# Identity signalled alone, bias scaling, gate rows and output weight splits moved, position loads spread over four batches

**Profile.** The page is one execution under the profiler, slowest core; times in us unless marked ns, Lnnn a source line. Parts: engine busy times, 40 slices in busy tenths (PEclk is TensorE's granted clock), DMA queues, the critical chain, the costliest instruction groups (busy, mean ns, idle before and its releaser), DMA issues. The chain is left out here.

```text
span 2055.3 us, 79486 instructions
## 1 busy us (share of the span) xinstructions
PE 1966.7 (96%) x33472; PEld 967.3 (47%) x33472; DVE 1708.9 (83%) x2218; ACT 1191.0 (58%) x3119; POOL 1027.9 (50%) x1339
## 2 busy tenths in 40 slices
PE   6996999999999999999999999999993899999998
PEld 4563444444444444444444444444442576666775
DVE  5684899999999999999999999999993777777774
ACT  3564666666666666666666666666661444544444
POOL 2333677777777777777777777777760000000000
PEclk9998999999999999999999999999996899999999
DMA  5678231223212412133122321232004122333220
GB/s 161 215 245 215 36 58 23 50 45 49 50 24 50 65 29 50 23 61 59 23 50 40 54 50 23 50 58 36 4 13 138 51 80 81 92 92 83 74 83 24
DMA packets 307116, 139.30 MB, mean 68 GB/s; under 512 B 210160, under 2 KB 294768, under 8 KB 306704
## 3 DMA queue, kind: packets, MB, share of 16 engines
q1 hardware_dynamic: 289368, 117.19, 26.4%
q10 hardware_dynamic: 17464, 17.81, 2.7%
HBM read 90.88 MB, written 44.07 MB: 66 GB/s over the span
## 5 line engine op out<-in xcount | busy, mean ns | idle before, releaser
L782 PE MATMUL s_ps<-e_shift,stat_e 128*32 128x512 f16 x12288 | 847.9, 381 | 0.0
L745 DVE TENSOR_REDUCE neg_max<-s_ps 128x2 f32<-128x1024 f32 x512 | 626.0, 1223 | 122.1 <-PE s_ps L798 122.1
L710 ACT ACTIVATE probs<-s_ps,shift 128x512 f32<-128x512 f32 x1024 | 694.1, 682 | 48.8 <-ACT shift L706 1.9
L678 POOL TENSOR_TENSOR stat_k<-q_rep,mask_b 128x128 f16<-128x128 f16 x1024 | 478.6, 499 | 386.2 <-PE s_ps L798 385.0
L751 DVE STREAM_TRANSPOSE pt<-probs 128x1024 f32<-128x1024 f32 x513 | 633.1, 1234 | 0.7 <-ACT probs L710 0.7
L782 PEld LDWEIGHTS s_ps<-e_shift,stat_e 128*32 128x32 f16 x12288 | 280.3, 96 | 436.2 <-issue 209.2
L682 POOL TENSOR_TENSOR stat_e<-q_shift,mask_r 128x1024 f16<-128x1024 f16 x256 | 484.4, 1892 | 0.0
L782 PE MATMUL s_ps<-k_rep,stat_k 128*32 128x512 f16 x4096 | 397.6, 379 | 0.0
L706 ACT ACTIVATE shift<-neg_max 128x2 f32<-128x2 f32 x512 | 104.4, 204 | 430.0 <-DVE neg_max L745 429.7
L814 PE MATMUL o_ps<-pt,vq 64*32 64x256 f32 x8496 | 325.6, 378 | 22.9 <-DVE pt L740 19.7
L1049 POOL TENSOR_TENSOR rstd<-vare,half 128x4 f32<-128x4 f32 x16 | 16.1, 1006 | 431.3 <-DVE vare L1091 431.3
(11 more groups left out here) (155 smaller groups left out, 1940.9 us busy)
## 6 DMA issues: line engine op xcount, KB each, us to landing
k_rep<-qk_scratch SPq DMA_DIRECT2D x60, 256.0 KB, 5.1
qk_scratch<-qk SPq DMA_DIRECT2D x95, 128.0 KB
x_in<-in_x SPq DMA_DIRECT2D x19, 512.0 KB, 5.9
o_scratch<-o_acc SPq DMA_DIRECT2D x17, 512.0 KB, 3.2
vq<-v_scratch SPq DMA_DIRECT2D x64, 128.0 KB, 5.0
inv<-inv_scratch SPq DMA_DIRECT2D x32, 256.0 KB
pv<-o_scratch SPq DMA_DIRECT2D x32, 256.0 KB
out_x<-y SPq DMA_DIRECT2D x16, 512.0 KB, 3.1
```

The lines of the kernel that those rows point to most:

```text
L678: last_ = nc.gpsimd.tensor_tensor(stat_k[:, slot, u], q, m, ALU.mult)
L710: nc.scalar.activation(probs[:, pp, u * T:(u + 1) * T], s_ps[:, pp, u], ACT.Exp, bias=shift[:, pp, u:u + 1], scale=SOFT, accum_out=sums[:, ...
L745: nc.vector.tensor_reduce(neg_max[:, pp], s_ps[:, pp], AX.X, ALU.max, negate=True)\
L782: last_ = nc.tensor.matmul(s_ps[32 * g:32 * g + 32, half, u], stat(g), moving(g), start=start, stop=stop, skip_group_check=True)
```

**Timings so far.**

| what | value |
|---|---|
| measured time, median of 3 runs (2059.61 to 2061.2) | 2060.79 us |
| profiled execution: own time, span | 2057.07 us, 2055.3 us |
| mean granted TensorE clock over the span | 0.982 |
| TensorE busy | 1966.7 us, 96% |
| VectorE, ScalarE busy | 1708.9 us (83%), 1191.0 us (58%) |
| TensorE busy in 0:20, 20:40, 40:60, 60:80 us | 6.30, 20.00, 17.48, 15.55 us |
| granted clock in the same four stretches | 1.00, 1.00, 0.91, 0.91 |
| TensorE busy in each 20 us from 80 to 180 us | 20.00 us, clock 1.00 |
| DMA share from 80 to 180 us | 0.69 to 0.82 |
| TensorE busy in 180:200 us | 2.97 us |
| 160 to 206 us: k_rep loads of 128 KB by SyncE, median from issue to landing | 4.8 us |

**Computes.**

```python
def reference(x, Wq, bq, Wk, bk, Wv, bv, Wpos, bpos, Wo, bo, router_w, router_b, w1, b1, w2, b2, c, wmod):
    # x [16, 512, 256], 16 heads of 16, c [16, 256]
    mod = (silu(c) @ wmod).reshape(16, 6, 1, -1)
    sa, ca, ga, sb, cb, gb = (mod[:, i] for i in range(6))
    ga = (2 * (ga >= 0) - 1) * maximum(abs(ga), 0.25)
    gb = (2 * (gb >= 0) - 1) * maximum(abs(gb), 0.25)
    h = layernorm(x) * (1 + ca) + sa
    # attention: Q, K, V = h @ W + b;  E = sinusoidal(2T - 1, D) @ Wpos + bpos
    # softmax((Q K^T + rel_to_abs(Q E^T)) / sqrt(dh)) @ V, then @ Wo + bo
    x = x + ga * attention(h)
    h = layernorm(x) * (1 + cb) + sb
    # ffn: router picks 4 of 16 blocks of w1 for each row; relu; w2
    return x + gb * ffn(h)
```

**Change tried.** The identity gets a semaphore of its own, on which TensorE's first transposes wait in place of the one shared with the three biases. VectorE scales the bias after it has made the first modulations. The gate rows (`g_sign`, `g_row`, `rows`) and the splits of `wo` and `wr` are made after the last batch. `rows` is stored after the last head loads, and SyncE waits for this store at the stage's end. The 16 position loads are issued four at a time behind the stores of batches 1 to 4, and SyncE's loop over the batches is unrolled.

```diff
--- before.py
+++ after.py
@@ -70,9 +70,9 @@
         return ins
 
 
-def load_positions(sp, scr, dst, h, done):
-
-    for r in range(R):
+def load_positions(sp, scr, dst, h, done, rows_of=range(R)):
+
+    for r in rows_of:
         at = T - S - S * r
         sp.dma_start(dst[r::R, :, 0:EW],
                      scr["e"][:, bass.ds(h, 1), :, at:at + EW].rearrange("l o d y -> (o d) l y")).then_inc(done, 16)
@@ -135,7 +135,7 @@
     qk_ps = pb("qk_ps", [P, 2 * KD, T], f32)
     v_ps = pb("v_ps", [P, 2, 2, D], f32)
 
-    c_in, small_in = sem("c_in"), sem("small_in1")
+    c_in, small_in, ident_in = sem("c_in"), sem("small_in1"), sem("ident_in")
     wmod_in = [sem(f"wmod_in{i}") for i in range(3)]
     gates_in = sem("gates_in")
     w_in, pos_in = sem("w_in"), sem("pos_in")
@@ -175,7 +175,7 @@
     e_stored = sem("e_stored")
     passage = sem("passage")
 
-    NSMALL = 4
+    NSMALL = 3
     OUTS = 9
     last = B - 1
     x4 = io["x"].rearrange("b (t p) d -> b p t d", p=P)
@@ -225,7 +225,7 @@
                     .then_inc(out_done[par], 16)
 
             kp = lambda ap: ap.rearrange("(k p) n -> p k n", p=P)
-            sp.dma_start(ident[:, :], io["ident"]).then_inc(small_in, 16)
+            sp.dma_start(ident[:, :], io["ident"]).then_inc(ident_in, 16)
             load_x(sp, 0, 0)
             for n, w in enumerate(("wq", "wk", "wv")):
                 sp.dma_start(w_full[:, :, n * D:(n + 1) * D], kp(io[w])).then_inc(w_in, 16)
@@ -245,13 +245,14 @@
                     dst = scr["e"][hl, k * H // KD:(k + 1) * H // KD]
                     sp.dma_start(dst.rearrange("h d y -> (h d) y"), part[:, k]).then_inc(e_stored, 16)
             sp.wait_ge(e_stored, 16 * 2 * KD)
-            for hp in (0, 1):
-                load_positions(sp, scr, keep["e_shift"][hp], hp, keep["e_in"][hp])
-            sp.wait_ge(rows_ready, 1)
-            sp.dma_start(scr["rows"], rows[:, :, :]).then_inc(misc_done, 16)
-            with sp.Fori(0, B // 2 - 3) as bb:
-                for par in (0, 1):
-                    store_qk(bb * 2 + par, par)
+            store_qk(0, 0)
+            for b in range(1, 5):
+                store_qk(b, b % 2)
+                hp = b // 3
+                rows_of = range(0, R // 2) if b % 2 else range(R // 2, R)
+                load_positions(sp, scr, keep["e_shift"][hp], hp, keep["e_in"][hp], rows_of)
+            for b in range(5, B - 6):
+                store_qk(b, b % 2)
             for par in (0, 1):
                 sp.wait_ge(out_done[par], 16 * OUTS * (1 + G * BG // 4))
             for b, (hl, keys) in zip(range(B - 6, B - 2), ((0, False), (0, True), (1, False), (1, True))):
@@ -260,10 +261,12 @@
             store_qk(B - 2, 0)
             store_qk(last, 1, last_one=True)
 
-            sp.wait_ge(misc_done, 16)
             for par in (0, 1):
                 sp.wait_ge(out_done[par], 16 * OUTS * (B // 2 + 1))
             load_head(sp, scr, keep, 0, 0, parts=(0, ), groups=(G // 2, G))
+            sp.wait_ge(rows_ready, 1)
+            sp.dma_start(scr["rows"], rows[:, :, :]).then_inc(misc_done, 16)
+            sp.wait_ge(misc_done, 16)
 
         @block.scalar
         def _(act):
@@ -329,10 +332,6 @@
                 nc.scalar.activation(e_hi[:, n // 2, (n % 2) * T:(n % 2) * T + T], qk_ps[:, n], ACT.Identity,
                                      bias=bias[:, 2, n // 2:n // 2 + 1]).then_inc(ehi_ready, 1)
 
-            act.wait_ge(wo_in, 32)
-            nc.scalar.mul(keep["wo_hi"][:, :, :], wo_full[:, :, :], WS).then_inc(wohi_ready, 1)
-            nc.scalar.mul(keep["wr_hi"][:, :, :], wr_full[:, :, :], WS).then_inc(wohi_ready, 1)
-
             def load_ahead(b, par):
                 act.wait_ge(xn_ready, b + 2)
                 load_x(act, b + 3, 1 - par)
@@ -350,6 +349,9 @@
             norm_out(last, 1)
             qkv_out(B // 2 - 1, 0)
             qkv_out(B // 2 - 1, 1, last_one=True)
+            act.wait_ge(wo_in, 32)
+            nc.scalar.mul(keep["wo_hi"][:, :, :], wo_full[:, :, :], WS).then_inc(wohi_ready, 1)
+            nc.scalar.mul(keep["wr_hi"][:, :, :], wr_full[:, :, :], WS).then_inc(wohi_ready, 1)
             for par in (0, 1):
                 act.wait_ge(out_done[par], 16 * OUTS * (B // 2 + 1))
             load_head(act, scr, keep, 0, 0, parts=(1, ), groups=(G // 2, G))
@@ -421,15 +423,14 @@
             own(nc.vector.reciprocal(c_e[:, :, :], c_r[:, :, :]))
             nc.vector.tensor_tensor(silu[:, :, :], cT[:, :, :], c_e[:, :, :], ALU.mult).then_inc(silu_ready, 1)
             norm(0, 0)
-            dve.wait_ge(small_in, 16 * NSMALL)
-            nc.vector.tensor_scalar(bias[:, :, :], bias[:, :, :], WS, None, ALU.mult).then_inc(bias_ready, 1)
-            dve.wait_ge(bias_ready, 1)
-
             first = qk_ps[:, 3, 0:2 * KD * B].rearrange("p (m b) -> p m b", b=B)
             dve.wait_ge(mods_ps, 1)
             own(nc.vector.tensor_copy(mods[:, KD * SA:KD * SA + KD], first[:, KD * SA:KD * SA + KD]))
             nc.vector.tensor_scalar(mods[:, KD * CA:KD * CA + KD], first[:, KD * CA:KD * CA + KD],
                                     1.0, None, ALU.add).then_inc(mods_ready, 1)
+            dve.wait_ge(small_in, 16 * NSMALL)
+            nc.vector.tensor_scalar(bias[:, :, :], bias[:, :, :], WS, None, ALU.mult).then_inc(bias_ready, 1)
+            dve.wait_ge(bias_ready, 1)
 
             dve.wait_ge(whi_ready, 1)
             low_part(nc.vector, wpos_lo[:, :, :], wpos_hi[:, :, :], wpos[:, :, :], WS).then_inc(poslo_ready, 1)
@@ -453,8 +454,15 @@
 
             own(nc.vector.tensor_scalar(mods[:, KD * CB:KD * CB + KD], mods[:, KD * CB:KD * CB + KD],
                                         1.0, None, ALU.add))
-            dve.wait_ge(gates_in, 16)
-
+            with dve.Fori(0, B // 2 - 1) as bb:
+                for par in (0, 1):
+                    b = bb * 2 + par
+                    high(b + 1, 1 - par)
+                    norm(bb + 1, par)
+                    qk_low(b, par)
+            high(last, 1)
+            qk_low(B - 2, 0)
+            qk_low(last, 1)
             own(nc.vector.tensor_scalar(g_sign[:, :, :], g_row[:, :, :], 0.0, 2.0, ALU.is_ge, ALU.mult))
             own(nc.vector.tensor_scalar(g_sign[:, :, :], g_sign[:, :, :], -1.0, None, ALU.add))
             own(nc.vector.tensor_tensor(g_row[:, :, :], g_row[:, :, :], g_sign[:, :, :], ALU.mult))
@@ -465,15 +473,7 @@
             dve.wait_ge(wohi_ready, 2)
             low_part(nc.vector, keep["wo_lo"][:, :, :], keep["wo_hi"][:, :, :], wo_full[:, :, :], WS)
             low_part(nc.vector, keep["wr_lo"][:, :, :], keep["wr_hi"][:, :, :], wr_full[:, :, :], WS)
-            with dve.Fori(0, B // 2 - 1) as bb:
-                for par in (0, 1):
-                    b = bb * 2 + par
-                    high(b + 1, 1 - par)
-                    norm(bb + 1, par)
-                    qk_low(b, par)
-            high(last, 1)
-            qk_low(B - 2, 0)
-            qk_low(last, 1)
+            dve.wait_ge(gates_in, 16)
 
         @block.tensor
         def _(pe):
@@ -523,7 +523,7 @@
             pe.wait_ge(silu_ready, 1)
             pe.wait_ge(wmod_in[0], 16)
             modulations(qk_ps[:, 3], range(0, 2 * KD)).then_inc(mods_ps, 1)
-            pe.wait_ge(small_in, 16 * NSMALL)
+            pe.wait_ge(ident_in, 16)
             turn(0, 0)
             pe.wait_ge(wmod_in[1], 16)
             pe.wait_ge(wmod_in[2], 16)
```

**Forecast.** TensorE taken as busiest wherever fed, so only its idle stretches and the handover count: 4.6 + 3.0 + 3.9 + 2 - 1 = 12.5 us; 2060.8 - 12.5 + 4.5 = 2052.8; predicted 2052.5 us, between 2047 and 2058.

**Outcome.** About level: a run takes 0.30% less time than it did.

| | before | after |
|---|---|---|
| median time | 2059.62 us (7 runs) | 2053.30 us (7 runs) |
| lowest to highest | 2058.10 to 2061.45 us | 2050.72 to 2056.73 us |
| profiled execution: own time, span | 2057.07, 2055.3 us | 2053.30, 2051.5 us |

The ratio is 0.9970 with a 95% interval of 0.9956 to 0.9983: 6.2 us less, between 3.5 and 9.1. The two profiled executions differ by 3.8 us.

What follows compares the result with a forecast made beforehand.

Steps and rivals of the forecast that it cites:

- Start, 4.6 us, by signalling the identity alone.: Projection start: TensorE's first transposes begin at 12.7 instead of 17.30, 4.6 us gained if the remaining modulation weights have landed.
- Idle time of the first batches, 3.0 us of VectorE, 3.9 us behind ScalarE's wait and 2 us of clock.: Batches 1 to 3: TensorE's waits for xn (3.0 us) and behind ScalarE's store wait (3.9) go; 2 us for clock.
- a guess at the clock: 40 to 80 us: idle time had lowered the granted clock to 0.91; 2 us gain put on that.
- Four position loads in a batch may bring 1 us of waiting back.: First batches: position loads spread four to a batch may cost 1 us of renewed waiting, subtracted from the gain.
- its way to a slower kernel: DMA queues absorb the earlier start, ScalarE still waits, 3 us kept, row store takes 6 us: 2064 us; slower 0.06.
- Stage end, 4.5 us for the rows' store behind the head loads.: Handover to attention: SyncE waits for the gate rows' store behind the head loads, moving everything after back some 4.5 us.
- The moved VectorE and ScalarE work fits into the drain.: Stage end: the moved VectorE and ScalarE work fits into the drain of the last stores.

**Why the prediction was right in its time, and where its terms were off.**

The prediction was 2052.5 us (2047 to 2058) for a measured 2053.3, 8.3 us less for a measured 6.2. The main cause is what it named: the stall of TensorE in the first batches is gone (batch 4 follows batch 3 after 8.7 us in place of 15.5), the start is 4.5 us earlier, and a part is paid back, in later waits for stores and at the stage's end by the wait for the gate rows' store. In the profiled executions the last projection store landed 9.1 us earlier (181.71 against 190.82 us), and attention began 4.3 us earlier (189.87 against 194.19), where its terms sum to 8.0. Two of them were mis-sized, both too small: the gain in the first batches by 2.4 us, the loss after them by 4.6. That they partly cancelled was luck. The profiled executions are 3.8 us apart and the medians 6.3, so the terms read from one trace need not be those of the median.

*Start, 4.6 us, by signalling the identity alone.* Right. The first transposes moved from 17.30 to 12.42 us. Of these 4.9 us, 0.4 are an earlier start of that whole execution. With this alone added to the kernel before, the ratio was 0.9977, which is 4.7 us (interval 1.4 to 8.2).

*Idle time of the first batches, 3.0 us of VectorE, 3.9 us behind ScalarE's wait and 2 us of clock.* Too small. Start and VectorE were to bring 7.6 us, and the lead (how much earlier VectorE copies a batch's h_hi, the high float16 part of its modulated x) was 7.8 us at batches 1 and 2 and 9.0 at batch 3. The stall was to bring 5.9 us with its clock, and the lead rose by 6.9 us, to 15.9 at batch 4: before the change batch 4 followed batch 3 after 15.5 us, where a batch otherwise takes 8.67. The term was put together from TensorE's idle row and a guess at the clock; the pitch of the batches gives it whole. The spreading of the position loads carries most of the result: with the 16 loads back in one block and all else changed, the ratio was 1.0001. Gate rows and weight splits put back ahead of the batches gave 0.9991 against 0.9970.

*"Four position loads in a batch may bring 1 us of waiting back."* This step failed. The lead fell by 5.6 us, from 15.9 us at batch 4 to 10.3 at batch 15, beside nine waits of ScalarE for the v stores (14.1 us in all). Of it 3.1 us went up to batch 9. There, issuing four loads took SyncE's queue 4.2 to 5.2 us, six stores 3.9 to 4.5 and a v store 0.5 to 0.9, some 9.5 us for a batch of 8.67, so the stores came later each time, and ScalarE began to wait for the tile that they empty. Another 2.9 us went in the one step from batch 9 to 10, behind a wait of 5.1 us for the stores of batch 6. There the queue was not late, as SyncE had itself waited 1.0 us for VectorE before the first of them; but the six took 6.5 us to issue, and ScalarE was released 10.7 us after the batch's v store was issued, where it had been 6.2 to 7.6 in its three waits before. With the same loads and only the store of the rows moved ahead, the trace shows 0.9 us lost up to batch 9 and 5.0 afterwards. So at most some 1 to 3 us of the loss are put down to the full queue in these two traces; the cause of the rest is open. Before the change 16 loads had been issued in 10.69 us, 0.67 each; beside the stores each took 1.1 to 1.3, and the prediction had not asked whether the queue had room. It had named the course as its way to a slower kernel, stores that take back the earlier start, and gave that too little in its sum. With two loads a batch over eight batches the lead kept 14.5 us, ScalarE's waits fell from 14.1 to 0.6 us, and the ratio was 0.9952 (0.9936 to 0.9968, against 0.9956 to 0.9983). With four loads of a ninth of the bytes the queue stayed as slow and the ratio was 0.9982. The Trainium skill, "DMA: Bandwidth & Descriptors", section "Issuing engines are not separate DMA queues", says that the time a sequencer takes to initiate a DMA is usually small relative to the DMA itself. Here it was not: 1.1 to 1.3 us to issue a load that landed in 4.6 (median), on a queue that had no such time to spare.

*Stage end, 4.5 us for the rows' store behind the head loads.* Right. From the landing of the last store to attention's first memset it took 8.16 us in place of 3.37, 4.8 us more. With the store issued ahead of the wait for the last stores it was 3.38 us again, attention's first matmul came 5.1 us earlier, and the ratio was 0.9954. The Trainium skill, "DMA: Bandwidth & Descriptors", section "Queues, rings and completion order", says that on each DMA engine descriptors are consumed in ring order; the traces are in line with it: behind the four head loads this store of 32 KB took 5.3 us to land and the barrier fell at 189.87, where behind the small position loads of the kernel before it took 1.8.

*The moved VectorE and ScalarE work fits into the drain.* Right: it ended at 177.0 us, the last stores landed at 181.7. Another 0.9 us went there unforeseen, as the lead was 10.0 us when the last v store was issued (174.74 against 184.74) and 9.1 when it had landed.

What stays open: after the position loads were over, six stores took 6.5 us to issue in place of 3.9 to 5, and the DMA engines moved less (139 to 155 GB/s in stretches of 2 us near 107 and 114 us, where the kernel before has no such stretch under 171 between 84 and 161 us). Such slow stretches came in the profiled executions of four of the six variants, at different batches, in two of them with no load spread among the stores. With two loads a batch none came, and none with four loads a batch and the gate rows first, whose v stores were 9.2 us apart and whose lead lost only 0.5 us after batch 4. Whether a late queue brings them about, or only meets them with no slack left, was not separated; so the number of loads in a batch is supported as the cause by the two loads a batch (whose interval overlaps that of the changed kernel) and by the few bytes, whose loads kept their number of rows, not proved. It also makes single traces weak: with the start alone the profiled execution took 2063.01 us where the median was 2054.88.

**What to carry to other kernels.**

Before small DMAs are laid between the stores of a loop, add up the issue times of that queue for one turn and compare with the turn: 16 loads spread by four were over it, spread by two they were not, and the second was worth 3.7 us more in the ratio, with intervals that overlap. A store whose landing a barrier waits for belongs ahead of the last wait for something else, not behind the loads that follow it; its place cost 4.8 us in the traces and 3.3 in the ratio. Measure a stall by the pitch of the loop's turns, not by the idle rows of one engine.

**What the runs showed of the hardware.**

The time to issue a small load on SyncE's queue hardly depended on its bytes: with four in a batch 1.1 to 1.3 us each for 35.9 KB in the changed kernel and 1.2 to 1.4 us for 4.0 KB, both beside the stores, against 0.67 us each for 16 in a row. In the other kernels with spread loads it was 0.9 to 1.7 us. Executions of one kernel can spread by 17 us: 2054.52 to 2071.54 us with the loads in one block behind the earlier start, where the profiled one, the longest, had 44.2 us of waits for v stores. With two loads a batch it was 2046.96 to 2055.62 us, six of seven runs up to 2050.43. Attention's start is bound by its barrier and not by the head loads: 5.1 us earlier at the barrier were 5.1 us at the first matmul.
